# A decoder layer on one core: the order of the shared expert's work in the tail of the second stage

## The diff under test

`x2` and `xhl_high` come first in ScalarE's step from step 18 on, with `we_high(.., 0)` at the end of that group; `sh_gate` moves from the end of a step to the next step, just ahead of `sh_high`, and a new `exp_again` computes an exponential of one column behind it while the router still has work. On VectorE `sh_low` goes ahead of `we_low`, `sh_add` a step later, and `st` ahead of `weights` from step 19 on. On TensorE both `sh_in` calls go ahead of `sh_out` from step 20 on, the first of them ahead of the step's other late work.

```diff
--- before.py
+++ after.py
@@ -1203,6 +1203,7 @@
         xvar = s2("xvar", [P, 2, 1])
         xrstd = s2("xrstd", [P, 2, 1])
         xshift = s2("xshift", [P, 2, 1])
+        warm = s2("warm", [P, 1])
 
         o_bank, shared_banks = banks[4], banks[0:4] + banks[5:8]
         o_heads = o_bank[:].rearrange("p (h d) -> p h d", h=NH)
@@ -1496,6 +1497,10 @@
                         wait(act, shlo_r, n)
                         act.activation(shid[:, b], gate_up(b, 0), ACT.Silu).then_inc(emptied[f"GU{b}"], 1)
 
+                def exp_again(n):
+                    if live(n, NCH) and live(n + FIRST_SH + 1 - 6):
+                        act.activation(warm[:], neghalf[:], ACT.Exp)
+
                 def sh_high(n):
                     if live(n, NCH):
                         act.wait_ge(emptied["GU0"], 2 * (n + 1))
@@ -1504,10 +1509,16 @@
                         act.activation(sh_hi[:], shid[:], ACT.Copy).then_inc(shhi_r, 1)
 
                 for i in range(NB + 11):
-                    sh_high(i - FIRST_SH - 1)
-                    we_high(i - 4, 0)
+                    if i < NB + 2:
+                        we_high(i - 4, 0)
                     x2(i - 6)
                     xhl_high(i - 6)
+                    sh_gate(i - FIRST_SH - 1, 0)
+                    sh_gate(i - FIRST_SH - 1, 1)
+                    sh_high(i - FIRST_SH - 1)
+                    exp_again(i - FIRST_SH - 1)
+                    if i >= NB + 2:
+                        we_high(i - 4, 0)
                     xk_high(i - 2)
                     xq_high(i - 2)
                     minT_(i - 3)
@@ -1523,8 +1534,6 @@
                     x1T_high(i)
                     oT_(i - 4)
                     we_high(i - 6, 1)
-                    sh_gate(i - FIRST_SH, 0)
-                    sh_gate(i - FIRST_SH, 1)
                 layer.on_scalar(act)
 
             @block.vector
@@ -1720,6 +1729,8 @@
                     mins(i - 3, 2)
                     mins(i - 3, 3)
                     min_parts(i - 3)
+                    sh_low(i - FIRST_SH - 1)
+                    sh_add(i - FIRST_SH - 2)
                     we_low(i - 7)
                     rsx_(i - 5)
                     ao_(i - 5)
@@ -1727,19 +1738,20 @@
                     xq_low(i - 2)
                     aT_low(i - 5)
                     places(i - 7)
+                    if i >= NB + 3:
+                        st(i - 5)
                     weights(i - 7)
                     if i == NB + 6:
                         dve.tensor_scalar(shared.fill_row[:], shared.count[:], -1.0, None, ALU.add).then_inc(shared.fill_r, 1)
-                    sh_low(i - FIRST_SH - 1)
                     slots_(i - 7)
                     payload(i - 7)
                     scores_(i - 6)
                     groups(i - 6)
                     picks(i - 6)
                     chosen(i - 6)
-                    st(i - 5)
+                    if i < NB + 3:
+                        st(i - 5)
                     x1T_low(i)
-                    sh_add(i - FIRST_SH - 1)
                     if i == NB + 7:
                         layer.count_tiles(dve)
                     if i == NB + 8:
@@ -1936,6 +1948,8 @@
                     q_proj(i - 2)
                     mins_T(i - 3)
                     x2_T(i - 6)
+                    if i >= NB + 4:
+                        sh_in(i - FIRST_SH, 0)
                     weighted(i - 4, 0, 1)
                     v_proj(i - 3)
                     ao_T(i - 5)
@@ -1947,9 +1961,13 @@
                     scores_T(i - 3, (2, 3))
                     out_proj(i - 5)
                     x1_T(i)
+                    if i >= NB + 4:
+                        sh_in(i - FIRST_SH, 1)
                     sh_out(i - FIRST_SH - 1)
-                    sh_in(i - FIRST_SH, 0)
-                    sh_in(i - FIRST_SH, 1)
+                    if i < NB + 4:
+                        sh_in(i - FIRST_SH, 0)
+                    if i < NB + 4:
+                        sh_in(i - FIRST_SH, 1)
                 for u in ("CN", "LG", "GU0", "GU1"):
                     pe.wait_ge(emptied[u], {"CN": NB // 2, "LG": NB, "GU0": 2 * NCH, "GU1": 2 * NCH}[u])
                 pe.wait_ge(xpv_rd, NB)
```

## The computation

```python
x1 = attn(x)                                   # stage 1
x2 = layernorm(x1 + xattn(x1, ctx))            # stage 2: 16 heads of 16
scores = sigmoid(x2 @ router_weight.T)         # 32 experts in 4 groups
topk_idx, topk_w = route(scores)               # best 4 of the best 2 groups
# stage 3: the routed experts, 128 wide each
y = sum_k topk_w[k] * ((silu(x2 @ gate[k].T) * (x2 @ up[k].T)) @ down[k].T)
# the shared expert, 256 wide, for every token
y += (silu(x2 @ shared_gate_w.T) * (x2 @ shared_up_w.T)) @ shared_down_w.T
out = layernorm(x2 + y)
```

## The kernel as it stood

| what | value |
|---|---|
| time, median of 3 runs | 784.97 us (781.94 to 786.12) |
| profiled execution, its own time | 782.49 us |
| its span | 780.7 us |
| PE (TensorE's matmuls) busy | 602.8 us, 77% |
| DVE (VectorE) busy | 519.4 us, 67% |
| ACT (ScalarE) busy | 483.8 us, 62% |
| POOL (GpSimd) busy | 479.4 us, 61% |

### Profiler output for the unedited kernel

The page is one execution under the profiler, slowest core; times in us unless marked ns, Lnnn a source line. Parts: engine busy times, 40 slices in busy tenths (PEclk is TensorE's granted clock), DMA queues, the critical chain, the costliest instruction groups (busy, mean ns, idle before and its releaser), DMA issues.

```text
span 780.7 us, 24572 instructions
## 1 busy us (share of the span) xinstructions
PE 602.8 (77%) x8258; PEld 490.8 (63%) x8258; DVE 519.4 (67%) x2067; ACT 483.8 (62%) x1325; POOL 479.4 (61%) x622
## 2 busy tenths in 40 slices
PE   2899999999997578787887767653887777767383
PEld 1678989888886456565655545543776666656162
DVE  2988999988884245998889866542554545455374
ACT  3889999998996246776767566501455555555122
POOL 4758999999898613447676745542055455545473
PEclk9999999999997769999999999766999999999788
DMA  8310000001000022254555532447443454442194
GB/s 291 106 27 3 3 2 3 3 19 46 2 2 3 1 68 76 76 164 137 172 147 160 153 127 75 142 130 209 118 121 104 111 157 129 140 133 76 48 352 150
DMA packets 53641, 77.81 MB, mean 100 GB/s; under 512 B 8456, under 2 KB 42512, under 8 KB 52880
## 3 DMA queue, kind: packets, MB, share of 16 engines
q1 hardware_dynamic: 42768, 56.50, 25.1%
q0 software_dynamic: 7632, 16.87, 6.0%
q10 hardware_dynamic: 3120, 2.88, 1.1%
HBM read 48.62 MB, written 27.49 MB: 97 GB/s over the span
## 4 chain that ended last, share of the span: by engine, by line
PE 25%; DVE 19%; issue 9%; another core or an unknown queue 5%; POOL 3%; ACT 2%; DMA 1%; DVEq 0%; ACTq 0%; POOLq 0%; SPq 0%
PE bank L2311 6%; DVE mnx L1541 4%; PE bank L2282 3%; PE bank L1766 2%; DVE we_lo L1581 2%; PE bank L2300 2%; PE bank L1919 2%; PE bank L2292 1%; PE bank L1856 1%; PE bank L2251 1%; PE bank L1838 1%; PE bank L1815 1%; POOL ya L2101 1%; DVE eh L2213 1%
## 5 line engine op out<-in xcount | busy, mean ns | idle before, releaser
L2093 POOL DMA_INDIRECT y_rows<-front,ix x95 | 93.5, 985 | 110.9 <-DVE ix L2197 85.5
L566 ACT ACTIVATE sc<-sc,mn 128x128 f32<-128x128 f32 x256 | 82.6, 417 | 2.4 <-DVE mn L785 2.4
L1390 POOL DMA_INDIRECT x_rows<-rows,slot_ix x64 | 64.2, 1003 | 22.4 <-issue 13.1
L2118 ACT ACTIVATE gT<-bank 128x512 f16<-128x512 f16 x95 | 56.4, 595 | 27.5 <-DVE eh_lo L2201 11.5
L785 DVE CUSTOM_DVE_ANT_0 sc<-bank,rel 128x128 f32<-128x128 f32 x256 | 57.6, 286 | 0.8 <-issue 0.5
L2193 DVE COPY front<-bank 128x256 f32<-128x256 f32 x63 | 26.4, 419 | 44.8 <-PE bank L2311 43.7
L1455 ACT ACTIVATE pT<-bank 128x512 f32<-128x512 f32 x64 | 33.9, 599 | 29.8 <-PE bank L1841 26.8
L794 DVE TENSOR_TENSOR pT_lo<-bank,pT_hi 128x512 f16<-128x512 f32 x64 | 43.1, 675 | 5.2 <-ACT pT_hi L573 5.1
L969 PE MATMUL bank<-hT,w_hi 128*128 128x128 f16 x384 | 41.9, 222 | 1.2 <-POOL hT L376 0.9
L1541 DVE TENSOR_REDUCE mnx<-bank 128x4 f32<-128x512 f32 x64 | 39.7, 682 | 4.1 <-PE bank L1815 4.1
L2127 ACT ACTIVATE eh_hi<-bank 128x128 f16<-128x128 f32 x63 | 17.3, 274 | 40.2 <-PE bank L2311 39.6
(11 more groups left out here) (318 smaller groups left out, 2405.7 us busy)
## 6 DMA issues: line engine op xcount, KB each, us to landing
east<-in_experts SPq DMA_DIRECT2D x32, 384.0 KB
hT<-x_rows SPq DMA_DIRECT2D x95, 129.0 KB
rows<-xhl SPq DMA_DIRECT2D x16, 512.0 KB, 5.0
hT<-y_rows SPq DMA_DIRECT2D x16, 512.0 KB, 5.4
x_rows<-pad_block SPq DMA_DIRECT2D x32, 129.0 KB, 2.7
wst<-in_wcat SPq DMA_DIRECT2D x8, 256.0 KB, 7.2
front<-in_ctx_t SPq DMA_DIRECT2D x16, 128.0 KB, 3.4
out<-fin ACTq DMA_DIRECT2D x16, 128.0 KB, 4.9
```

The source lines that it names most:

```text
L566: done = act.activation(sc[:, g, j], sc[:, g, j], ACT.Exp, bias=mn[:, n % 2, g, j:j + 1], scale=-1.0)
L1390: pool.indirect_dma_start(shared.x_rows, bass.IndirectOffsetOnAxis(ap=slot_ix[:, n, k:k + 1], axis=0), rows4[:, q, k], None).then_inc(shar ...
L2093: pool.indirect_dma_start(c.y_rows, bass.IndirectOffsetOnAxis(ap=ix[:, n % IX], axis=0), yo[:, n % YO], None, bounds_check=NDEST - 1, oob_ ...
L2118: act.activation(gT[:, n % U], GT_BANK[n % len(GT_BANK)], ACT.Copy).then_inc(gt_r, 1)
```

## A guess before measuring

The second stage's tail was taken as a ring of short steps between engines, none saturated. Routing 9 us and shared steps 10 us earlier make 19 us; with 5 us given back, 784.97 - 14 = 771 us, range 759 to 781 us.

## Timing with the edit

Change in run time: -1.5%.

The changed kernel takes 770.79 us (median of 10 executions, 768.27 to 775.8) against 783.14 us for the kernel before, run on the same chip beside it (779.09 to 787.8). The ratio is 0.9847, with a 95% interval of 0.9817 to 0.9877: 1.5% faster. The ratios in this document are estimated from all executions of both kernels, so they differ a little from the quotient of the two medians. The profiled execution took 769.14 us, that of the kernel before 782.49 us.

A forecast was written before the change was run, and what follows sets the result against it.

The forecast's parts named there:

- routing 9 us earlier: ScalarE in the second stage's tail: rows first, about 3.0 us over about three steps, plus the router's table load; together 9 us.
- the last shared steps: TensorE, end of second stage: input products issued before previous output products fill a 2.5 us gap over four steps, 10 us.
- 5 us given back: Expert stage: gathers move only by the routing's 9 us, not 19, and early tiles are limited by transfers; 5 us lost.
- The tiny exponential: ScalarE, behind the gates: loads the table in a gap, sparing the router's exponential its 1.28 us wait.
- The way to the other side: Gates wait for rows, VectorE held at shared low part: over 1.3 us on some eight steps, 790 us; slower 0.05.

## Review

### Why the time was right and the steps that led to it were not

The time was forecast as 771 us, 14 us less than the 784.97 us of then, from three terms: routing 9 us earlier, the last shared steps 10 us shorter, 5 us given back in the expert stage. The kernel took 770.79 us against 783.14 us beside it; in the profiles the span fell by 13.3 us, of which 0.2, 12.1 and 1.0 us belong to the three terms. The main cause of the outcome is the second: the pairs of the shared expert got further ahead. TensorE makes the input products of the next pair (`sh_in`) while the hidden values of the last pair are still being split, and VectorE makes their low part (`sh_low`) earlier and adds the output products to the rows (`sh_add`) later, out of the way of the next pair's product (`sh_mult`). The stretch from the routing's end to the end of the shared expert fell from 36.9 to 24.8 us. Of this, about 7 us are less idle time of TensorE, and the rest is work of TensorE that was done before the stretch began. With VectorE's `sh_low` and `sh_add` put back the whole gain was gone (ratio 1.0004), and without TensorE's new order more than half of it (0.9934 instead of 0.9847).

- **The last shared steps, 10 us.** The mechanism was right in kind and the size near, 12.1 us, but not by the working. The prediction took a gap of 2.5 us four times; TensorE's four waits for `sh_low` were 4.4, 10.0, 2.5 and 2.5 us, and the longest stood behind a pause of ScalarE (7.3 us, with no releaser in the profile) that the prediction didn't see. And it credited the gain to TensorE's order alone ("Input products issued before the previous output products fill the gap"), while that order alone gave nothing (1.0006): the wait for `sh_low` ahead of the output products became a wait of 11.9 us for `sh_mult` ahead of the input products, since VectorE's program has `sh_add` of the last pair in front of `sh_mult` of the next. In that trace 10.7 us of it stand behind one `sh_add` that started 7.7 us after its products were there, so a pause that fell on VectorE has a part in it, and how large a part isn't shown. Moving `sh_low` forward and `sh_add` a step later was the other half; the prediction saw `sh_low`'s place only as a danger and `sh_add` not at all.
- **Routing 9 us earlier.** This is the step that failed: the rows, put first on ScalarE, were to win about 3 us on each of some three steps. The last value that the gathers need from the routing came at 519.17 us before and 518.99 us after. The normalised rows did come 2.1 us earlier on the last full step (not 3.0, as their shift was ready 0.8 us later), but the copy that the router reads came 1.0 us later (502.83 to 503.81 us), behind the gates, the split and two table loads. The prediction took the time at which the rows were written for the time at which their reader had them. With ScalarE's order and the earlier statistics alone the kernel was half a per cent slower (ratio 1.0054).
- **The tiny exponential, 1.28 us.** It was to load the table for the router's exponential in a gap behind the gates. The table load did leave the router's exponential, but not for a gap: it and the gates' own load now stand ahead of the router's copy, in the same step. ScalarE's work on the last full step shows this: the two loads start at 499.21 and 502.41 us, the copy at 503.81 us. The Trainium skill, in "ScalarE: Activation LUTs", section "What ACT_TABLE_LOAD costs", gives about 1,283 ns for a load and a further drain of about 1,380 ns; this trace agrees on the load (1.28 us) and shows no such drain behind it, as the exponential starts at 503.70 us, 0.01 us after the end of the load that began at 502.41 us.
- **What else held the routing.** This is one reading of the trace; no run undid it alone. The chain of waits of the kernel after (start, duration, what) goes from VectorE's `sh_low` (L1716) and `sh_add` (L1721), now ahead of the weights' low part (L1590), to the last transfer of expert weights, to ScalarE's copy of it (L1424), and only then to the next gates (L1498):

```profile
502.42 0.69 DVE front L1716
503.12 0.60 DVE xs L1721
503.71 0.94 DVE we_lo L1590 x2
504.68 3.56 DMA east<-in_experts
...
509.24 0.61 ACT we_hi L1424
509.87 1.28 ACT L1498
511.17 0.39 ACT front L1498
```

  That transfer was issued at 500.65 us before and 504.68 us after, and ScalarE now waited 3.4 us for it, where it had not waited before. `sh_mult` of that pair stands ahead of the routing's last places and weights on VectorE, so this held the routing once more.
- **5 us given back, since the gathers would set the start.** They didn't. The first gathers of the expert stage were issued at 535.4 us in both kernels, and yet that stage came 12.3 us earlier, with the last `sh_add`. In the five changed kernels that were compared with 783 us, it is 223.6 to 225.1 us from the last `sh_add` to the end of the span (224.6 before), while their first gathers were issued anywhere from 535.4 to 545.6 us. In two more on another chip it is 220.3 and 221.9 us.
- **The way to the other side.** VectorE held at the early `sh_low`, and gates behind the rows, were to cost over 1.3 us on some eight steps. With the rows first alone there was a loss, of 0.5%; VectorE's early `sh_low`, with the later `sh_add`, was on balance the largest gain: 1.6% on top of the rest, between runs on two chips that were each compared with the kernel before on the same chip.

The routing was put 9 us too high, the shared steps 2 us too low, and the expert stage lost 5 us on paper where it won 1. That these errors came out nearly even was luck: a right time doesn't vouch for the sum behind it.

### What to carry to other kernels

When work is moved ahead on one engine to fill a wait, look at what releases the moved work on the engine that feeds it: the order of that engine's program can hold it behind the very result that it was to overtake, and then the wait only changes its name. Rows that are written earlier are worth only what their last reader gets earlier, so follow them through to the reader, table loads included. To find what sets the next stage's start, measure from each candidate to the end in several variants: one whose distance stays the same is a likely cause, and one whose distance moves by 10 us is not.

### What the runs showed of the hardware

Between 5 and 16 us after `fill_row` (the last value that the padding needs from the routing), while the padding and the last scatter are under way, an engine stood for several microseconds in each of the eight profiles, and the profile names nothing that released it. TensorE's input products came with gaps of up to 1.4 us, 4.3 to 5.6 us in all in four of them ("issue"); a gate of ScalarE stood 7.3 to 10.3 us in six (the second of a pair in five of them, the first in the other), and VectorE's `sh_add` 10.1 and 10.3 us in the two that have TensorE's new order and `sh_add` in its old place ("remote"). Which engine it hits differs from kernel to kernel, and part of what a new order costs or gives in these traces is what waits behind that engine. The longest of these pauses ends 14.7 to 15.6 us after `fill_row` in all eight, and within 1.3 us of the end of the first padding transfers (in the kernel after 533.72 and 533.65 us). So the routing's end may well count after all, by way of the padding and this pause, though not by way of the gathers; no run moved the padding to try it. The Trainium skill, in "Runtime: NRT & Kernel Launch", section "Instruction fetch mechanics", says that each engine fetches its instructions through a DMA queue of its own and that this is mostly hidden; whether these pauses are such fetches behind the bulk transfers was not tried here.
